# Row transfers of the first layer spread over query tiles, third query tile moved up, value copies of the second layer at the fourth step

**Profile.** The page is one execution under the profiler, slowest core; times in us unless marked ns, Lnnn a source line. Parts: engine busy times, 40 slices in busy tenths (PEclk is TensorE's granted clock), DMA queues, the critical chain, the costliest instruction groups (busy, mean ns, idle before and its releaser), DMA issues. The chain is left out here.

```text
span 2432.4 us, 44867 instructions
## 1 busy us (share of the span) xinstructions
PE 1789.8 (74%) x15531; PEld 1031.2 (42%) x15531; DVE 1605.3 (66%) x4519; ACT 1140.5 (47%) x2105; POOL 1365.6 (56%) x1356
## 2 busy tenths in 40 slices
PE   8997787787687678874987888988988768883000
PEld 4555455445345456551333443443344346562000
DVE  8477587677678664576785778888878266384222
ACT  4663554454444356651545655545454547672000
POOL 0162166667756675774577770361144377677776
PEclk9998798789789798995788887988798879996555
DMA  9940101201203687874123221212121388784221
GB/s 360 342 194 30 44 3 58 78 6 43 81 20 124 246 278 243 279 242 126 41 83 77 57 78 29 66 63 57 34 72 58 127 296 287 251 286 146 59 60 56
DMA packets 143465, 309.20 MB, mean 127 GB/s; under 512 B 30668, under 2 KB 45644, under 8 KB 137340
## 3 DMA queue, kind: packets, MB, share of 16 engines
q1 hardware_dynamic: 110472, 239.16, 29.2%
q0 software_dynamic: 32768, 67.17, 9.1%
HBM read 163.12 MB, written 142.70 MB: 126 GB/s over the span
## 5 line engine op out<-in xcount | busy, mean ns | idle before, releaser
L1548 POOL DMA_INDIRECT slots_in<-g_xs,g_place x512 | 518.0, 1012 | 305.9 <-ACT b_pT L2653 156.2
L2653 ACT ACTIVATE b_pT<-b_psE 128x512 f32<-128x512 f32 (+3 forms) x768 | 329.9, 492 | 341.2 <-PE b_psE L2550 206.1
L2406 DVE TENSOR_REDUCE b_peak<-b_psM 128x1 f32<-128x512 f32 (+3 forms) x768 | 388.7, 549 | 127.6 <-PE b_psM L2533 90.6
L1575 POOL DMA_INDIRECT r_xs<-slots_out,g_place x336 | 326.8, 973 | 115.7 <-issue 96.2
L2530 PE MATMUL b_psM<-b_stacks 72*128 72x512 bf16 (+3 forms) x768 | 260.8, 380 | 39.1 <-DMA b_stacks<-k_parts 18.2
L2546 PE MATMUL b_psE<-b_stacks 75*128 75x512 bf16 (+3 forms) x768 | 238.2, 363 | 32.2 <-ACT b_pT L2653 30.8
L1575 POOL DMA_INDIRECT g_xs<-slots_out,g_place x176 | 175.4, 997 | 82.8 <-issue 50.9
L2560 PE MATMUL b_psV<-b_pT,b_vb 128*32 128x512 f32 (+3 forms) x1536 | 186.4, 567 | 6.4 <-ACT b_ctxu L2660 3.1
L2530 PEld LDWEIGHTS b_psM<-b_stacks 72*128 72x128 bf16 x768 | 79.7, 106 | 208.4 <-DVE b_peak L2406 112.1
L2159 DVE COPY m_staged_w<-wgd 128x192 f32 x512 | 109.0, 283 | 81.8 <-PE m_psY L1864 72.9
L2159 DVE COPY n_staged_w<-wgd 128x192 f32 x512 | 109.0, 283 | 76.8 <-PE n_psY L1864 66.9
(11 more groups left out here) (665 smaller groups left out, 3978.5 us busy)
## 6 DMA issues: line engine op xcount, KB each, us to landing
wgd<-in_w_gdT SPq DMA_DIRECT2D x20, 1536.0 KB, 9.3
slots_in<-g_xs SPq DMA_DIRECT2D x26, 1024.0 KB
m_rows<-slots_in SPq DMA_DIRECT2D x104, 256.0 KB
slots_out<-m_y SPq DMA_DIRECT2D x104, 256.0 KB
n_rows<-slots_in SPq DMA_DIRECT2D x104, 256.0 KB
slots_out<-n_y SPq DMA_DIRECT2D x104, 256.0 KB
key_dash<-a_dashes SPq DMA_DIRECT2D x32, 512.0 KB, 6.2
a__arg<-key_dash SPq DMA_DIRECT2D x32, 512.0 KB
```

Of the source, the lines that this page charges most:

```text
L1548: self.nc.gpsimd.indirect_dma_start(self.G.slots_in[self.h], bass.IndirectOffsetOnAxis(self.G.place[:, TPH * self.h + t, k:k + 1], 0), sel ...
L1575: self.nc.gpsimd.indirect_dma_start(self.rows(i)[:, k, :], None, self.G.slots_out[t // TPH], bass.IndirectOffsetOnAxis(self.G.place[:, t, ...
L2406: nc.vector.reduce_max(to, taking()[:, 0:size], AX.X).then_inc(m_taken, 1)
L2653: nc.scalar.activation(pT[:, e % KEPT, h, q0:HALF], psE[:, j % BANKS, q0:HALF], ACT.Exp, scale=SCALE).then_inc(e_taken, 1)
```

**Old kernel.**

| what | value |
|---|---|
| median of the runs | 2441.15 us |
| the profiled execution's own time | 2434.3 us |
| its span | 2432.4 us |
| busy, share of the span | PE 74%, VectorE 66%, GpSimd 56%, ScalarE 47% |
| stage of batch 1: start, first weighing of a query tile (L1007) | 199.0, 324.5 us |
| stage of batch 2: the same | 386.1, 515.9 us |
| stage of batch 3: the same | 578.4, 710.1 us |
| feed-forward of the last batch: start | 772.2 us |
| expert stage: start | 807.4 us |

**Computes.**

```python
def _encoder_forward(x, ...):                       # block 1
    q, k, v = (einsum('bnd,dhk->bnhk', x, W) for W in (Wq, Wk, Wv))
    qf = _softmax_kernel_feats(q, proj, True)       # exp(dash - diag - max over features)
    kf = _softmax_kernel_feats(k, proj, False)      # exp(dash - diag - global max)
    kv = einsum('bnhm,bnhd->bhmd', kf, v)
    num = einsum('bnhm,bhmd->bnhd', qf, kv)
    den = einsum('bnhm,bhm->bnh', qf, sum(kf, axis=1))
    out1 = _layernorm(x + einsum('bnhd,hdo->bno', num / den, Wo), ln1_g, ln1_b)
    return _layernorm(out1 + (elu(out1 @ W1 + b1) @ W2 + b2), ln2_g, ln2_b)

x = x + _encoder(_layernorm(x))
x = x + _experts(_layernorm(x))     # each token goes to 8 of 160 experts, plus the shared one
x = x + _attention_b(_layernorm(x)) # causal, 16 heads of 8
x = x + _experts(_layernorm(x))
```

**Modification.** The first layer's stages of batches 2 and 3 issue fewer transfers in the feed-forward (3 once instead of 6 twice, and none at the first key tile beyond its own) and 4 a key tile instead of 5; 3 more follow the weighing and the fold in each of the first five query tiles. Every stage from batch 1 on issues 8 transfers of its newly routed batch behind the last query tile. The feed-forward of the last batch issues 3 and then 9. The addition of the bias to x moves from the head of the feed-forward to its second half. TensorE computes query tile 2 and its features ahead of the output fold, and ScalarE copies the folded output weights one tile later. In the second layer the value copies stand at the fourth step of a group.

```diff
--- before.py
+++ after.py
@@ -60,7 +60,8 @@
 CHUNKS = 10
 CHUNK = EXPERTS // CHUNKS
 BPH = BATCH // HALVES
-SEND_A_KEY_TILE, SEND_A_QUERY_TILE, SEND_IN_FFN, SEND_IN_ROUTE = 5, 2, 6, 5
+SEND_A_KEY_TILE, SEND_A_QUERY_TILE, SEND_IN_FFN, SEND_IN_ROUTE = 4, 2, 3, 5
+SEND_BEHIND_FFN, SEND_A_LATE_QUERY_TILE, SEND_BEHIND_QUERIES = 9, 3, 8
 FIRST_SEND = 5
 SEND_A_STEP = 2
 BESIDE = 12
@@ -1026,8 +1027,6 @@
 
             for t in range(TPB):
                 fold_key_squares(t)
-                if b >= 2 and t == 0:
-                    scatters[(b - 2) // BPH](SEND_IN_FFN)
                 if b >= 2:
                     scatters[(b - 2) // BPH].of_batch(b - 2)(SEND_A_KEY_TILE)
             fold_squares(0)
@@ -1042,6 +1041,10 @@
                 weigh(t)
                 if t + 2 < TPB:
                     fold_squares(t + 2)
+                if b >= 2 and t < FIRST_SEND:
+                    scatters[(b - 2) // BPH].of_batch(b - 2)(SEND_A_LATE_QUERY_TILE)
+            if b:
+                scatters[p // BPH].of_batch(p)(SEND_BEHIND_QUERIES)
 
         @block.tensor
         def _(pe):
@@ -1171,11 +1174,12 @@
             add_kv(TPB - 1, range(HA))
             query(1)
             query_dash(1)
+            query(2)
             spread_sums()
+            query_dash(2)
             fold_output()
-            query(2)
             for t in range(1, TPB + 2):
-                if t + 1 < TPB:
+                if 1 < t < TPB - 1:
                     query_dash(t + 1)
                 if t >= 3:
                     project(t - 3)
@@ -1298,6 +1302,7 @@
                 if t == 0:
                     act.wait_ge(sums_spread, 1)
                     nc.scalar.activation(ksum[:], psC[:].rearrange(both), ACT.Copy).then_inc(ksum_ready, 1)
+                if t == 1:
                     act.wait_ge(vkwo_done, 1)
                     nc.scalar.activation(vkwo[:].rearrange("p c o -> p (c o)"), psB[:, 2:4, :].rearrange(both), ACT.Copy).then_inc(vkwo_ready, 1)
                 if t >= 2:
@@ -1396,12 +1401,12 @@
 
 def ffn_on_gpsimd(nc, pool, G, F, N, b, B, send):
     x, own = G.x[:, b, :, :], B.own
-    nc.gpsimd.tensor_tensor(x, x, F.o2b[:].unsqueeze(1).to_broadcast([P, TPB, DM]), ALU.add).then_inc(B.x_ready, 1)
     for u in range(UNITS):
         here = slice(PER * u, PER * (u + 1))
-        if send:
-            send(SEND_IN_FFN)
         if u:
+            nc.gpsimd.tensor_tensor(x, x, F.o2b[:].unsqueeze(1).to_broadcast([P, TPB, DM]), ALU.add).then_inc(B.x_ready, 1)
+            if send:
+                send(SEND_IN_FFN)
             pool.wait_ge(B.y_ready, u)
         nc.gpsimd.tensor_tensor(own[:, here, :], N.y[:, here, :], F.g1[:].unsqueeze(1).to_broadcast([P, PER, DM]), ALU.mult).then_inc(B.scaled, 1)
         pool.wait_ge(B.scaled, u + 1)
@@ -1504,8 +1509,7 @@
         @block.gpsimd
         def _(pool):
             ffn_on_gpsimd(nc, pool, G, F, N, b, B, send)
-            pool.wait_ge(B.up_taken, 2 * FFC)
-            send(SEND_IN_FFN)
+            send(SEND_BEHIND_FFN)
 
         @block.vector
         def _(dve):
@@ -2228,6 +2232,7 @@
     SIDE_FROM = (34, 9, 9, 9)
     FIRST_TILES = 2
     TURNED_FIRST = 2
+    VALUES_STEP = 3
     assert NS * HG % BANKS == 0
 
     places = [(e, part) for steps in (EARLY_STEPS, LATE_STEPS) for e in steps for part in range(PARTS)]
@@ -2725,14 +2730,14 @@
             for b in range(BATCH):
                 last = b == LAST
                 for g in range(GB):
-                    if g > 1 and not last:
-                        pool.wait_ge(slot_done, b * GB + g)
-                        pool.wait_ge(v_taken, b + 2)
-                        for done in range(g) if g == 2 else (g - 1,):
-                            values(b + 1, done)
                     for e in range(NS):
                         pool.wait_ge(e_taken, ((b * GB + g) * NS + e + 1) * HG + BANKS)
-                        if b and g == 0 and e == 3:
+                        if g > 1 and not last and e == VALUES_STEP:
+                            pool.wait_ge(slot_done, b * GB + g)
+                            pool.wait_ge(v_taken, b + 2)
+                            for done in range(g) if g == 2 else (g - 1,):
+                                values(b + 1, done)
+                        if b and g == 0 and e == VALUES_STEP:
                             pool.wait_ge(slot_done, b * GB)
                             values(b, GB - 1)
                         step = (b * GB + g) * NS + e
```

**After the run.** The edit cost 1.0% of the run time.

The changed kernel takes 2463.36 us (median of 11 runs, 2451.69 to 2474.74), against 2439.45 us for the kernel before in the same runs. The ratio is 1.0101, with a 95% interval of 1.0071 to 1.0132: slower by 1%. The profiled execution took 2468.44 us, its span is 2466.5 us.

A forecast was written before the change was run, and what follows sets the result against it. VectorE set the query tiles' pace, about 6.5 us each; with the added transfers GpSimd, at 9.0 us, was to become the limit in batches 2 and 3. Terms: +20 - 7 - 5 - 3 - 2 = +3 us, 2444 us, between 2428 and 2460.

The forecast's parts named there:

- Three transfers in each of five query tiles: First layer, batches 2 and 3: GpSimd needs 9.0 us a tile and becomes the limit, about 10 us a stage, +20 us.
- Eight transfers behind the queries: End of a stage: the transfers take 10 us beside 11 us in which GpSimd idled, so about nothing.
- Fewer transfers ahead of the queries: Stage start to first weighing, batches 2 and 3: 23 transfers fewer give back two thirds of 10.5 us, -7 us.
- The feed-forward of the last batch: Its second sum has the same 7.44 us wait for GpSimd as batch 3's stage and loses some 5 us.
- The third query tile sooner: First layer, the two stages GpSimd does not bound: VectorE waits less for that tile, 1.3 us each, -3 us.
- The value copies of the second layer at the fourth step: Second layer: copies had waited 3.63 us with gathers queued behind them; moving them gives -2 us.
- The strongest way to the other side: First layer: GpSimd's lateness hides behind VectorE, two stages lose only 4 us each, key part returns all 10.5 us: 2429 us.

**Why the prediction was wrong.**

The kernel became 1% slower, 24 us in the medians, where 3 us were forecast with an upper bound of 2460 us. The main cause is where the row transfers were put, and it has two parts: 21.4 us were lost in the query tiles of batches 2 and 3, and 15.7 us at the ends of the stages, where eight transfers made GpSimd the last engine to finish. 13.7 us came back elsewhere in the first layer. The first part was forecast; the second is the miss. (A weighing below is GpSimd's multiplication by the sum of the keys, one a query tile. The changes by stage are read from one profile of each kernel.)

**Three transfers in each of five query tiles: +20 us forecast, +21.4 us measured.** The step was right. GpSimd's own work of 5.2 us a tile and three transfers at 1.26 us make 9.0 us, and three intervals between weighings are 9.0 us each, with no wait of GpSimd for another engine; where two more transfers stand it is 11.5 us. First to last weighing went from 48.8 and 48.0 to 59.0 and 59.2 us. With these transfers moved into the key tiles the two fell to 45.5 and 44.7 us, and the kernel took 2438.15 us, 1.0007 (0.9979 to 1.0036) of the kernel before. So beside the new order of the query tiles they cost 28.0 us: they also took away the 3.3 us a stage by which the earlier third query tile shortens this stretch where GpSimd isn't the limit.

VectorE's normalisation was stretched in these tiles (4.49 us in one tile, 2.60 us in the mean of all instead of 1.97), beside GpSimd's weighing and fold, which end at 535.0 us. VectorE's instruction ends at 536.1, 1.1 us later, as long as it takes alone (1.22 us). The Trainium skill, "SBUF — State Buffer", section "Who interferes with whom", says that a VectorE instruction with two inputs in SBUF contends with a GpSimd instruction that reads SBUF, and that this contention is an exclusive lock. The rows agree with that: VectorE's instruction ended 1.1 us after GpSimd's two. The stretching isn't what set the pace, since GpSimd had no gap to wait in; with the transfers gone the mean is 1.95 us.

**Eight transfers behind the queries: forecast as free, measured at 15.7 us. This is the step that failed.** The forecast set the 10 us that they take against 11 us in which GpSimd idled at the end of a stage, and so counted GpSimd as free until the next stage starts. The idle time was not all slack. A stage ends when the drains of all engines are over, a drain being the instruction in each engine's queue that ends when the engine's work before it is over, and GpSimd's drain in batches 2 and 3 lasts until 5.3 us after its last instruction (592.2 against 586.9 us). Before, that drain ended at 572.4 us and VectorE's at 577.1 us in batch 2: the slack was 4.7 us, not 11. The eight transfers took 11.2 us there, and GpSimd's drain then ended 6.3 us after VectorE's. In batch 1 the slack was 9.4 us, and GpSimd's drain ended 2.8 us after VectorE's. From the last weighing to the next stage it takes 3.2, 6.2 and 6.3 us longer in batches 1, 2 and 3. With those eight transfers alone taken away, and one more put in each key tile, these stretches were back at 13.4, 13.7 and 14.1 us, the lengths before the change, and the kernel took 2449.06 us (1.0071 of the kernel before, 1.0045 to 1.0097), 14.3 us less than the changed kernel.

To leave them out doesn't win the full 15.7 us, because the same transfers have to go somewhere else: with one more in each key tile the expert stage starts 11.6 us sooner than in the changed kernel.

How long the drain outlasts GpSimd's last instruction goes with the number of transfers that the stage has issued in all, in every one of the six kernels:

| transfers issued in the stage | stages | end of GpSimd's last instruction to end of its drain (us) |
|---|---|---|
| 0 | batch 0 | 0.05 to 0.12 |
| 6 | batch 1, without the eight behind the queries | 0.5 to 0.6 |
| 12 | last feed-forward with its 3 and 9 transfers | 1.8 |
| 14 | batch 1, with the eight behind the queries | 1.9 |
| 18 | last feed-forward with the transfers of before | 2.0 to 2.1 |
| 64 | batches 2 and 3, every kernel | 5.3 |

Two of these ends in the changed kernel, batch 1 and the last feed-forward, first GpSimd's last transfers, with start and duration in us, then its drains, with the duration in ns:

```profile
381.00 0.97 POOL L1552 DMA_INDIRECT slots_in<-g_xs,g_place  x1 [0.30 <-issue]
823.01 0.97 POOL L1552 DMA_INDIRECT slots_in<-g_xs,g_place  x1 [0.30 <-issue]
```

```profile
L98 POOLq DRAIN  x1: 16222/16222/16222, 367.6 to 367.6; - x1
L98 POOLq DRAIN  x1: 15890/15890/15890, 809.9 to 809.9; - x1
```

With 64 it was 5.3 us with and without transfers in the query tiles, and whether a transfer or a weighing came last. It doesn't go with the number of GpSimd's instructions of all kinds either (34 in batch 0's stage, 17 in the changed last feed-forward). No kernel issued another number than 64 in batches 2 and 3, so this is a pattern and not a cause that was tested; what GpSimd does in that time is open.

**Fewer transfers ahead of the queries: -7 us forecast, -6.4 us measured** (0.4 in batch 2, 6.0 in batch 3). The sum came out by luck: two thirds were expected back, and batch 3 gave back 6.0 of its 6.2 us and batch 2 only 0.4 of its 4.3 us. In batch 2 VectorE's sums of the key tiles did run 2.5 to 4.5 us ahead, but TensorE now does 1.9 us of work for the third query tile ahead of the spreading of the key sums, for which the first weighing waits: it waited 3.82 us instead of 2.22 us. With all transfers put back and the new order kept the first weighing of batch 2 came 3.6 us later than before.

**The feed-forward of the last batch: -5 us forecast, -2.9 us measured.** The wait of its second sum for GpSimd was taken to be that of batch 3's stage, 7.44 us, but was 4.50 us here. It is gone, and VectorE waits 0.92 us for TensorE instead.

**The third query tile sooner: -3 us forecast, -4.4 us measured** in batches 0 and 1 (2.7 and 1.7 us, the longer end of batch 1's stage left out). First to last weighing gains 3.3 us in batch 1, and the first weighing comes 1.6 us later. With all transfers put back and the rest of the change kept the kernel took 2431.85 us, 0.9986 (0.9962 to 1.001) of the kernel before, so this gain is seen in the profile and isn't clear of noise in the time. Batch 1's share is not clear of noise in the profile either: with the first layer unchanged and only the value copies moved these two stages took 0.5 and 1.8 us less than in the profile of the kernel before.

**The value copies of the second layer at the fourth step: -2 us forecast, no difference shown.** Alone they gave 0.9998 (0.9974 to 1.0023), an interval in which 2 us can't be seen.

The steps other than the end of the stages add up to 21.4 - 6.4 - 2.9 - 4.4 = +7.7 us. With the 15.7 us it is 23.4 us, what the profiles show at the start of the expert stage. With the eight transfers behind the queries left out the kernel took 2449.06 us, inside the forecast range. The strongest way to the other side, that GpSimd's lateness hides behind VectorE, did not come about: GpSimd had 1.25 us of slack a tile, and 3.8 us were added.

**What to carry to other kernels.**

Before work is put into an engine's idle time at the end of a stage, look at that engine's drain at the meeting point and compare its end with the other engines': the slack is the distance between those two ends, not the idle time that the timeline shows in front of the next stage. GpSimd's drain ended 5.3 us after its last instruction in the stages that issued 64 transfers. When small pieces of work are moved between tiles, sum the engine's work for each tile and compare it with the pace of that tile; a total that falls elsewhere doesn't pay for one that goes over the pace here.

**What the runs showed of the hardware.**

GpSimd's drain at the end of a stage outlasted its last instruction by 0.1 us where the stage had issued no indirect transfer, by 0.5 to 0.6 us with 6, by 1.8 to 2.1 us with 12 to 18, and by 5.3 us with 64, in all six kernels. The drains of TensorE and VectorE in the rows shown here lasted 2.03 us at most.

Most indirect transfers of the first layer took GpSimd 0.95 to 0.97 us, with 0.30 us to the next. In the changed kernel the first behind a fold of a query tile mostly took 1.01 us, the first behind a weighing 1.81 us, and the longest 2.11 us.
